# A recommendation kernel on one core: fifteen warm-up matmuls for twenty, and an early copy on ScalarE

## What was changed

`FIRST_WARM` goes from 20 to 15, and the plan's constant `FIRST_HOT_US`, at which the model of TensorE, VectorE and ScalarE begins, from 7.9 to 6.5. After issuing the loads of the first hot stage's two tables, ScalarE waits for the zeros that VectorE writes at the very start and copies one column of them into `y_sb`, whose first real contents come at the end of the kernel. Before, ScalarE's first computing instruction was the multiplication at L707.

```diff
--- before.py
+++ after.py
@@ -33,10 +33,10 @@
 
 
 LOOKUP_US, LANDS_US, LANDS_LATE_US, FIRST_LOOKUP_US = 1.25, 2.7, 5.0, 5.6
-FIRST_HOT_US, HOT_STAGE_US, JOIN_US = 7.9, 5.2, 1.6
+FIRST_HOT_US, HOT_STAGE_US, JOIN_US = 6.5, 5.2, 1.6
 TURN_US, COPY_US = 0.7, 0.8
 BLOCK_US, SUM_US, SWITCH_US, PRODUCT_US, SIGNAL_US = 0.86, 0.86, 0.17, 1.15, 0.2
-FIRST_WARM, HALF_WARM = 20, 12
+FIRST_WARM, HALF_WARM = 15, 12
 REDUCE_US, BANK_US = 3.85, 0.7
 FOLD_US, FOLDED_US, FOLD_LATE_US = 1.25, 6.5, 1.5
 BURST_BLOCKS = 4
@@ -712,6 +712,10 @@
                 wait_front(act, i)
                 load_table(2 * i)
                 load_table(2 * i + 1)
+                if i == 0:
+
+                    act.wait_ge(zeros_ready, 1)
+                    act.copy(y_sb[:, 0:1], zeros[:, 0:1])
             for i in range(len(HOT_STAGES)):
                 bytes_of(i)
                 if i >= 1:
```

## The computation

```python
e = jnp.stack([tbl_0[ids[:, 0]], ..., tbl_31[ids[:, 31]]], axis=1)   # 512 x 32 x 64
row_idx, col_idx = np.triu_indices(32, k=1)
p, q = e[:, row_idx, :], e[:, col_idx, :]
z = jnp.einsum('bpe,fpe,bpf->bp', p, kernel, q)                      # 512 x 496
h = jnp.concatenate([z, dense_ctx], axis=1)
h = jnp.maximum(h @ W_top1 + b_top1, 0.0)
h = jnp.maximum(h @ W_top2 + b_top2, 0.0)
y = h @ W_top3
```

## Where the time went without the edit

| | us |
|---|---|
| median of 3 runs | 215.51 (215.41 to 215.52) |
| the profiled execution | 214.88 |
| its span in the trace | 213.1 |
| TensorE busy | 206.9 (97%) |
| VectorE busy | 160.4 (75%) |
| ScalarE busy | 145.7 (68%) |
| GpSimd busy | 118.8 (56%) |

### One profiled run, no edit

The page is one execution under the profiler, slowest core; times in us unless marked ns, Lnnn a source line. Parts: engine busy times, 40 slices in busy tenths (PEclk is TensorE's granted clock), DMA queues, the critical chain, the costliest instruction groups (busy, mean ns, idle before and its releaser), DMA issues.

```text
span 213.1 us, 4278 instructions
## 1 busy us (share of the span) xinstructions
PE 206.9 (97%) x1264; PEld 88.5 (42%) x1264; DVE 160.4 (75%) x164; ACT 145.7 (68%) x1057; POOL 118.8 (56%) x126
## 2 busy tenths in 40 slices
PE   7999998999999999999999999999999999999994
PEld 2355543333453535454453444444344333333441
DVE  0697548688888998989999987999899999801000
ACT  0555412101599796999999989999899999921313
POOL 4777877777777777887777787773113231100000
PEclk9999999999999999999999999999999999999999
DMA  5555956145128458399999999999996989600000
GB/s 159 175 168 170 299 119 178 28 94 159 32 42 264 124 134 261 73 193 282 243 272 295 248 285 229 217 233 215 225 200 136 185 173 201 126 0 0 0 0 0
DMA packets 14655, 34.28 MB, mean 161 GB/s; under 512 B 4141, under 2 KB 4401, under 8 KB 14505
## 3 DMA queue, kind: packets, MB, share of 16 engines
q0 software_dynamic: 6816, 16.79, 39.6%
q1 hardware_dynamic: 6152, 15.05, 22.8%
q10 hardware_dynamic: 1664, 2.18, 3.3%
HBM read 16.18 MB, written 0.00 MB: 76 GB/s over the span
## 4 chain that ended last, share of the span: by engine, by line
PE 68%; issue 11%; DVE 9%; DMA 5%; POOL 3%; ACT 2%; ACTq 1%; DVEq 0%
PE u_ps L888 21%; PE z_ps L920 11%; PE u_ps L596 7%; PE u_ps L872 6%; DVE prod L810 5%; DMA gathered<-in_tbl,ids_sb 5%; PE u_ps L843 5%; DVE early L810 3%; PE t_ps L852 3%; PE u_ps L883 3%; PE u_ps L933 2%; PE t_ps L819 2%; PE z_ps L843 2%; PE u_ps L835 2%; PE u_ps L878 2%
## 5 line engine op out<-in xcount | busy, mean ns | idle before, releaser
L739 ACT ACTIVATE early<-early 128x64 f32<-128x64 f32 x512 | 122.4, 246 | 3.8 <-DVE early L810 3.8
L739 ACT ACTIVATION_READ_ACCUMULATOR early<-early 128x1 f32 x512 | 98.2, 192 | 0.0
L889 PE MATMUL u_ps<-factor,k_sb 64*128 64x512 f32 x160 | 79.1, 612 | 0.0
L888 PE MATMUL u_ps<-factor,k_sb 64*128 64x512 f32 x160 | 78.7, 610 | 0.4 <-DVE early L810 0.4
L679 POOL DMA_INDIRECT gathered<-in_tbl,ids_sb x64 | 62.1, 970 | 19.5 <-issue 19.5
L810 DVE TENSOR_TENSOR prod<-u_ps,split 128x1024 f32<-128x1024 f32 x52 | 60.5, 1217 | 3.6 <-PE u_ps L889 2.9
L810 DVE TENSOR_TENSOR prod<-u_ps,factor 128x1024 f32<-128x1024 f32 x40 | 46.4, 1218 | 6.0 <-PE u_ps L889 6.0
L888 PEld LDWEIGHTS u_ps<-factor,k_sb 64*128 64x128 f32 x160 | 26.8, 186 | 44.6 <-issue 42.4
L687 POOL DMA_DIRECT2D prod<-prod x26 | 24.1, 927 | 31.9 <-DVE prod L810 31.4
L679 POOL DMA_INDIRECT quads<-in_tbl,ids_sb x32 | 32.7, 1023 | 12.1 <-issue 9.4
L810 DVE TENSOR_TENSOR early<-u_ps,quads 128x1024 f32<-128x1024 f32 x32 | 37.6, 1217 | 2.2 <-PE u_ps L872 2.2
(11 more groups left out here) (52 smaller groups left out, 133.8 us busy)
## 6 DMA issues: line engine op xcount, KB each, us to landing
prod<-prod POOLq DMA_DIRECT2D x26, 512.0 KB, 5.9
k_sb<-in_kern SPq DMA_DIRECT2D x9, 768.0 KB, 5.7
split<-factor SPq DMA_DIRECT2D x48, 64.0 KB
prod<-in_tbl ACTq DMA_DIRECT2D x8, 224.0 KB
early<-in_hot_ids SPq DMA_DIRECT2D x4, 256.0 KB, 4.4
swapped<-factor SPq DMA_DIRECT2D x8, 128.0 KB, 5.2
gathered<-in_tbl,ids_sb POOLq DMA_INDIRECT x64
w_sb<-in_w SPq DMA_DIRECT2D x1, 1024.0 KB
```

What stands on the lines that cost most here:

```text
L739: last = act.activation(one, one, ACT.Copy, accum_out=batch_z[:, 2 * (w % 2) + t, z:z + 1])
L888: pe.matmul(u[:, 0, :], k[0:E, :], factor[0:E, J, :], start=True, stop=True)
L889: last = pe.matmul(u[:, 1, :], k[E:P, :], factor[E:P, J, :], start=True, stop=True)
```

## On the chip

Slower: a run takes 0.7% more time than it did.

| | median, us | lowest to highest | runs |
|---|---|---|---|
| before | 215.45 | 214.72 to 215.52 | 6 |
| with the change | 216.77 | 216.35 to 217.29 | 6 |

The ratio is 1.007, with a 95% interval of 1.0051 to 1.0089. The profiled execution of the changed kernel took 216.98 us with a span of 215.1 us; that of before 214.88 us and 213.1 us.

A forecast was written before the change was run, and what follows sets the result against it. The prediction took the kernel's start to be bound by TensorE's chain. Of 0.52 to 0.6 us off the front it counted 0.5 us kept: 215.5 - 0.5 = 215.0 us, range 214.3 to 215.8.

The forecast's parts named there:

- That the table load would move into ScalarE's idle time: Front, ScalarE: the copy draws the 1.28 us load from 7.53 to about 3 us; without it time stays at 215.5.
- That the low-half matmuls would start 0.52 to 0.6 us earlier: First hot stage, TensorE: the low half follows the last one-hot's two matmuls at about 9.35 us, not 9.93 us.
- That five warm-up matmuls are worth 1.08 us: TensorE's start: five fewer warm-up matmuls take 1.08 us off, but alone buy nothing, as one-hots still end at 8.96 us.
- That the front's gain would be kept to the end: Downstream of the front: little waits on a fixed clock, the gather should move up too, and 0.5 us is kept.
- That the new orders could be left out of the sum: Plan's start constant falls 1.4 us; blocks, lookups and fold transfers may be ordered anew, with no term in the 215.0 us.
- the danger: GpSimd stands before its lookups, the gather lands later, TensorE waits about 1 us longer at 125 us: 216.0 us; slower 0.13.

## Looking back

### Why the prediction was wrong

Forecast was 215.0 us, faster by 0.5 us, with a range of 214.3 to 215.8 us. Measured was 216.77 us.

The main cause of the loss is one entry of TensorE's static order. The plan's start constant, lowered from 7.9 to 6.5, moved the sum of round 18 three blocks earlier. This sum brings four blocks' products down to rows of z, once GpSimd's adding transfers (the fold) have joined them. With the change TensorE reaches this sum at 116.73 us, while its fold transfer, issued at 107 us with the change and without, lands at 118.21 us; TensorE stands for 1.5 us, the blocks behind the sum can't start, and VectorE, which multiplies their products, runs dry for 1.8 us. With that one sum put back behind its three blocks, and all else of the change kept, the kernel took 215.09 us beside 215.59 us of the kernel before (ratio 0.9972, 95% interval 0.9942 to 1.0002). With that one sum moved early in the kernel before, and nothing else, it took 217.48 us; with the constant alone, 217.36 us.

- **That the table load would move into ScalarE's idle time: right.** It was foreseen at about 3 us and stands at 3.16 us. The Trainium skill, ScalarE: Activation LUTs, section "What ACT_TABLE_LOAD costs", gives about 1283 ns for the load and, for every switch to a different set, about 1380 ns of drain with it. The trace agrees with the first, 1.28 us. Behind this first load of the kernel no drain appears: in the kernel before it began at 7.53 us, and the first activation followed at 8.83 us.
- **That the low-half matmuls would start 0.52 to 0.6 us earlier: right as a mechanism, uncertain in size.** In the first hot stage the multiplications with the low halves of the table's words waited 0.52 us for ScalarE's first tile; this wait is gone in all three kernels with the copy. With the one sum put back, VectorE's one-hots began at 5.68 us (5.70 us in the kernel before) and the low half at 9.23 us, 0.70 us before the 9.93 us of the kernel before. In the profiled execution of the changed kernel the indices landed later, the one-hots began at 6.19 us, and the low half at 9.93 us again. That start moves from one execution to the next (5.68 to 6.29 us in seven profiles, with the copy and without). Counted from it, the low half begins after 3.55 to 3.74 us in the three kernels with the copy and after 3.97 to 4.23 us in the four without, so the new front is worth some 0.2 to 0.7 us there.
- **That five warm-up matmuls are worth 1.08 us: mis-sized, with no effect that the runs show.** The prediction took 0.215 us for each of them, the rate at 2.4 GHz. But twenty took 6.29 us and the fifteen 6.12 us, because TensorE went over from one matmul in 0.43 us (512 columns at 1.2 GHz) to one in 0.215 us at 4.9 us in one execution and at about 6.7 us in the other. The granted clock in the profile's rows reads 1.00 over this stretch in the kernel before, and the mean of either execution is 1.000, so the change is seen in the spacing of the matmuls alone.
- **That the front's gain would be kept to the end: wrong for a larger gain, open for one of 0.5 us.** The prediction took the small wait (0.3 us) for a gathered table at 125 us as a sign that little stands in the way, and held that the gather would move up with TensorE's chain. With 16 matmuls of the fourth hot stage left out, which cuts the front by 1.73 us, the kernel took 215.10 us beside 215.21 us. The gather was issued 0.88 us earlier, but landed 0.92 us later; the wait for it grew from 0.3 to 1.6 us, and 0.8 and 0.4 us went to two others. The wait of 0.3 us meant that the gather had just become the limit. Whether a part of 0.5 us is kept, the runs don't settle: with the new front and the old orders the kernel took 215.32 us, with the one sum put back 215.09 us, beside 215.59 us, and both intervals reach 1.
- **That the new orders could be left out of the sum: wrong, and this is the step that decided the sign.** The prediction saw that the constant fell by more than the front could gain, so that work is ordered anew, and gave 0.13 to slower. It named fold transfers as the danger, but on GpSimd's side: GpSimd standing in front of a fold whose product isn't there yet, and the gather late. The two traces issue the fold at 107.00 and 106.98 us, and TensorE waits for no gather in the changed kernel. What moved was the reader, the sum on TensorE, which came 9.75 us after the issue in place of 12.3 us. The row that could have told it is a fold transfer's time to land in that stretch of the kernel before, 12.7 and 13.0 us for the two that follow this one, against the 1.25 + 6.5 us that the plan's own constants allow from the start of its issue.

### What to carry to other kernels

In a kernel whose order comes from a model, a constant of the model is a change of its own: compare the orders, entry by entry, and price each swap by the landing time of what the moved entry waits for, in the stretch where it now stands. A gain at the front is worth only as much as the next resource that runs at its own pace lets through, and a very short wait for a transfer late in the chain can mark that limit, as the 0.3 us did here. To tell a new front from a new order, put the constant and the front into separate kernels.

### What the runs showed of the hardware

- TensorE's change to the faster rate falls at another time in each execution, although the engine did the same warm-up matmuls from 1.19 us on in all: at about 4.9 us in the kernel before, 5.0 to 5.1 us in three others, 5.5 and 5.9 us in two more, and 6.7 us in the changed kernel. A count of warm-up matmuls that is tuned on one execution is thus tuned on one such moment.
- The time to land of the fold transfer (an adding transfer of 512 KB) that was issued near 107 us was 11.2 to 12.7 us in five of the six traces that have it and 8.4 us in the sixth, the one with the new front and the old orders; the page of before has 5.9 us as the median of all 26. The folds and the lookups share queue 0: the 16.79 MB that it moved are the 26 folds and the 96 lookups. The Trainium skill, DMA: Bandwidth & Descriptors, section "SWDGE vs HWDGE vs iDMA", says that accumulating in a transfer is open to GpSimd's path alone, so the folds can't be moved to SyncE's queue; no run here tried it.
- TensorE's idle 1.5 us went with 2.0 us of loss. VectorE, which had no idle time in that stretch before, stood for 1.77 us behind it, and for 0.57 us ahead of it, where a stage's transposes had moved next to another sum. With the sum put back VectorE still stood for 0.58 us at 113.34 us, and TensorE's wait of 0.47 us for the late gather at 125.45 us hid it.
